# A recurrent attention layer with a feed-forward layer on one core: every fp32 TensorE product cut into two halves of 64 partitions, and the background products dealt anew

## The chip, the cores and the metric

The kernel runs on one core of one Trainium2 chip. The metric is the device time of one launch in microseconds (us), as the median of several runs. TensorE (PE, with its weight loads listed as PEld), VectorE (DVE), ScalarE (ACT), GpSimd (POOL) and SyncE (SP, which issues the transfers here) run side by side and wait for each other by semaphores.

## What is computed

One layer of 2048 tokens with 512 features. The first half is a recurrence over chunks of 16 tokens with a state matrix for each of 16 heads, the second a gated feed-forward network whose weights are rounded to fp8 values. Cut to what matters:

```python
q = silu(x @ Wq); k = l2norm(x @ Wk); v = x @ Wv; beta = sigmoid(x @ Wbeta) * 2
def step(S, inp):                      # one chunk of 16 tokens, all heads
    kh = einsum('bchd,bhde->bche', ki, S)
    kh_hat = (kh - mean(kh)) * rstd(kh)
    g = w * kh_hat + b - (vi - ki); gw = g * w
    v_new = (gw - mean(gw) - kh_hat * mean(gw * kh_hat)) * rstd
    A = tril(qi @ ki.T) * eta
    qh = qi @ S - A @ v_new
    o = qi + ln(qh)
    S = S - (ki * ei).T @ v_new
    return S, o
og = rmsnorm(o * sigmoid(x @ Wg1 @ Wg2)) * norm_w
x = x + layernorm(og @ Wo)
h = layernorm(x)
x = x + layernorm((silu(h @ q8(gate_w) * gs) * (h @ q8(up_w) * us)) @ q8(down_w) * ds)
```

## The kernel before

The tokens are cut into 16 tiles of 128, each tile into 8 chunks (`NC`, index `j`). One tile index `t` runs over all engines' programs; in step `t` the chunks of tile `t` go through the recurrence (`scan`), tile `t+1` is prepared (`prep`: normalised x turned, q, k, v, gate and beta products, the layouts that the recurrence reads), tile `t-1` is finished (`post`: gate, rms norm, the product with `Wo`), tile `t-2` gets its residual (`tail`), and the feed-forward network works on pairs of tiles (`PAIR`, 256 tokens) in six pieces `r` per pair, three in each step `t`. After tile 15 five more steps (`DRAIN`) finish the rest. `s` is `t % 2` and `h` is `t // 2`, so an even tile has `s == 0`.

Each engine has its own program, written out by hand in the same order of `t` and `j`; nothing reorders instructions, and semaphores (`Steps`, `Each`) tie the engines. In each chunk TensorE does, in this order:

- `read_state`: eight products with 64 columns of weights (L466 gives `kh`, L475 starts `qh`);
- background products, chosen by `j`;
- `write_state`: eight products (L489 is the update of the state, L496 adds `A @ v_new` from 64 rows of `ATB` and `VX`), waiting for `VX`, which VectorE makes from `kh` in the chain `bn` (L1226) to `vx` (L1262);
- more background products, until the next chunk's `read_state`, which waits for the new state `S` (VectorE, L1269).

Names in the rows: `SQ` is the state with the chunk's q; `BDk`, `BDq`, `BDkR` are block diagonal layouts of k and q; `xn_dv_rT`, `q_kn_th` are buffers with three uses one after the other; `bank` is any PSUM bank. `PA[0]` and `PA[1]` are the two banks through which all of the preparation goes, so its steps follow each other bank by bank: xnT, q, beta and g1, k, kT2, dT, cen, brow in the one; qT, v, kT1, gate, wo in the other.

An fp32 product stands as two records in the trace (so `x4` in the program is `x8` in the trace); a turn (`nc.tensor.transpose`, L393) and an fp32r product (feed-forward, L526 and L559) stand as one. The feed-forward products keep 128 columns of weights in fp32r before and after the change. `ffn_g` is 16 products of 256 columns, `ffn_u` is 8 for each `q`, `ffn_down(p, r, k)` is 4 products of 512 columns. A piece `r` is thus 32 products of 256 and 8 of 512 columns.

In the first four and a half steps the engines also round the feed-forward weights to fp8 (`exponent`, `magic`, `shift`, `quantize`), one unit per chunk: two activations on ScalarE, two or three operations on VectorE.

Of the kernel before, what the change touches and what calls it, by code (L numbers as in the profile page):

```python
# [14 lines left out]
P = 128  # L15
# [69 lines left out]
def build(nc, x, wq, wk, wv, wo, wbeta, wg1, wg2, norm_w, ln_w, ln_b, gate_w, up_w, down_w,  # L85
# [15 lines left out]
    with ctx:  # L101
# [8 lines left out]
        Wg1, Wb = sb("Wg1", KD * DG), sb("Wb", KD * H)  # L110
        Wg2 = sb("Wg2", D, rows=DG)
# [12 lines left out]
        g1T = sb("g1T", P, rows=DG)  # L124
# [57 lines left out]
        s_zero, s_eps = sem("s_zero"), sem("s_eps")  # L182
# [144 lines left out]
        def _(sp):  # L327
# [14 lines left out]
            for dst, src in ((Wg2, wg2), (nw, norm_w), (wR, ln_w), (bR, ln_b), (wF, ln_wf), (bF, ln_bf)):  # L342
                sp.dma_start(dst[:, :], src).then_inc(s_small, 16)
# [38 lines left out]
        def _(pe):  # L382
            mm = nc.tensor.matmul

            def proj(dst, W, n, blocks=range(KD)):
# [20 lines left out]
            def prep_beta(t):  # L406
                pe.wait_ge(*prep_v.at("kR", t))
                for k in range(KD):
                    ins = mm(PA[0][0:DG, 0:P], Wg1[:, k * DG:(k + 1) * DG], xnT[:, k * P:(k + 1) * P],  # L409
                             start=(k == 0), stop=(k == KD - 1))  # L410
                ins.then_inc(*prep_t.one("g1"))
                for k in range(KD):
                    for lo in range(2):
                        ins = mm(PA[0][lo * 64:(lo + 1) * 64, P:P + H], xnT[:, k * P + lo * 64:k * P + (lo + 1) * 64],
                                 Wb[:, k * H:(k + 1) * H], start=(k == 0), stop=(k == KD - 1), skip_group_check=True)
                ins.then_inc(*prep_t.one("beta"))

            def prep_k(t):
                pe.wait_ge(*prep_a.at("q", t))
# [8 lines left out]
            def prep_vv(t):  # L428
                pe.wait_ge(*prep_v.at("qR", t))
                proj(PA[1][:, :], Wv, D).then_inc(*prep_t.one("v"))  # L430
# [6 lines left out]
            def prep_dT(t):  # L437
                pe.wait_ge(*prep_a.at("beta", t))
                turn(PA[0], dv, prep_t.one("dT"))

            def prep_gate(t):
                pe.wait_ge(*prep_a.at("BDk", t))
                for m in range(4):
                    ins = mm(PA[1][:, m * P:(m + 1) * P], Wg2[:, m * P:(m + 1) * P], g1T[:, :], start=True, stop=True)  # L444
                ins.then_inc(*prep_t.one("gate"))

            def prep_cen(t):

                pe.wait_ge(*prep_a.at("rT", t))
                mm(PA[0][:, :], cst[:, C_CEN:C_CEN + P], rT[:, :], start=True, stop=True).then_inc(*prep_t.one("cen"))  # L450

            def prep_brow(t):
                pe.wait_ge(*prep_v.at("rR", t))
                mm(PA[0][:, 0:P], cst[:, C_REP:C_REP + P], bx[:, :], start=True, stop=True).then_inc(*prep_t.one("brow"))
# [24 lines left out]
            def write_state(n, j, s):  # L479
# [20 lines left out]
            def post_wo(n):  # L500
# [8 lines left out]
                for g in range(4):  # L509
                    ins = mm(PA[1][:, :], ogT[:, g * P:(g + 1) * P], Wo[:, g * D:(g + 1) * D], start=(g == 0), stop=(g == 3))  # L510
# [53 lines left out]
            def body(t, s, h):  # L564
# [3 lines left out]
                for j in range(NC):  # L568
# [1009 lines left out]
```

## Time and profile before

| | |
|---|---|
| median of 3 runs | 952.71 us (950.28 to 953.48) |
| the profiled execution | 949.95 us, of which its span is 948.2 us |
| PE busy | 854.5 us, 90% of the span |
| PEld, DVE, ACT, POOL busy | 615.3, 672.0, 502.7, 482.1 us |
| moved by DMA | 28.37 MB |

The profile's busy time of PE counts a product from its start to its modelled end, and products overlap; how long one takes from the engine's time is read from the distance between starts. "Granted clock" is the share of full speed that TensorE's throttle allows.

### The profile page before, as it was taken

The numbers are of one execution on the slowest core, as the hardware profiler recorded it, in microseconds if no ns is written. First come the engines' busy times: TensorE is split into PE (matmuls) and PEld (weight loads), VectorE is DVE, ScalarE is ACT, GpSimd is POOL, SyncE is SP. The second block draws the span as 40 slices with busy tenths as digits, with TensorE's granted clock in tenths as the row PEclk, the third lists the DMA queues.
The fourth block names the chain that finished last, engine by engine and source line by source line (L and its number), as shares of the span: only waits on it lengthen the run. The fifth ranks groups of instructions, "written<-read, shape, count | busy, mean of one in ns | idle before, by whom it ended". The sixth has DMA issues, their size and how long they took to land.

```text
span 948.2 us, 21272 instructions
## 1 busy us (share of the span) xinstructions
PE 854.5 (90%) x7480; PEld 615.3 (65%) x7480; DVE 672.0 (71%) x2691; ACT 502.7 (53%) x1314; POOL 482.1 (51%) x858
## 2 busy tenths in 40 slices
PE   6777676878989999999999999999999999979795
PEld 3445453545756676767767676767676767767694
DVE  2676877778777677777876778677777777767432
ACT  1657465555766555564646565555555464633222
POOL 5345546446555555555464646455564555446312
PEclk9775877679989999999999999999999999979998
DMA  7011121111110001000100001000100010001000
GB/s 255 23 46 45 34 67 35 35 56 46 57 34 1 25 1 45 3 23 2 46 1 24 2 9 39 24 2 2 46 1 24 2 45 2 2 1 46 0 24 22
DMA packets 16714, 28.37 MB, mean 30 GB/s; under 512 B 3520, under 2 KB 3520, under 8 KB 16608
## 3 DMA queue, kind: packets, MB, share of 16 engines
q1 hardware_dynamic: 16608, 27.02, 9.0%
q8 instruction: 59, 0.97, 0.4%
q14 instruction: 47, 0.39, 0.1%
HBM read 22.82 MB, written 4.19 MB: 28 GB/s over the span
## 4 chain that ended last, share of the span: by engine, by line
PE 73%; DVE 13%; POOL 7%; ACT 3%; issue 3%; DMA 1%; SPq 0%; POOLq 0%; DVEq 0%; ACTq 0%
PE bank L387 17%; PE bank L526 15%; PE bank L559 9%; PE bank L510 6%; PE bank L489 5%; PE bank L496 4%; PE bank L466 4%; PE bank L393 3%; POOL rho L972 2%; PE bank L475 2%; PE bank L450 2%; PE bank L444 2%; PE bank L409 2%; DVE work L1253 1%; DVE work L1257 1%
## 5 line engine op out<-in xcount | busy, mean ns | idle before, releaser
L972 POOL TENSOR_TENSOR rho<-sy,cst 128x2 f32<-128x2 f32 x128 | 89.8, 702 | 294.4 <-DVE sy L1226 294.4
L489 PEld LDWEIGHTS bank<-VX,BDkR 128*64 128x64 f32 x1024 | 43.4, 144 | 105.0 <-issue 60.0
L489 PE MATMUL bank<-VX,BDkR 128*64 128x64 f32 x1024 | 61.0, 243 | 52.2 <-DVE VX L1262 51.2
L1269 DVE TENSOR_TENSOR SQ<-SQ,bank 128x128 f32<-128x128 f32 x128 | 36.9, 288 | 99.0 <-PE bank L489 98.2
L782 ACT ACTIVATE qhR<-bank 128x64 f32<-128x64 f32 x128 | 28.5, 223 | 135.5 <-PE bank L496 131.9
L559 PE MATMUL bank<-DW,fh 128*128 128x512 f32 x192 | 88.4, 460 | 1.5 <-DVE fl L1336 1.5
L741 ACT ACTIVATE BDkR<-kR,cst 128x128 f32<-128x128 f32 x256 | 81.3, 395 | 0.0
L559 PE MATMUL bank<-DW,fl 128*128 128x512 f32 x192 | 76.7, 400 | 0.0
L1053 POOL TENSOR_TENSOR fl<-f,fh 128x512 fp32r<-128x512 f32 x32 | 45.4, 1418 | 52.0 <-ACT fh L680 31.4
L1248 DVE SCALAR_TENSOR_TENSOR work<-work,rho,rR 128x32 f32<-128x32 f32 x256 | 53.3, 249 | 25.8 <-POOL rho L972 25.3
L526 PE MATMUL bank<-xh,GW 128*128 128x256 f32 x384 | 66.7, 297 | 3.1 <-DVE xl L1319 2.8
L466 PEld LDWEIGHTS bank<-SQ,BDk 128*64 128x64 f32 x1024 | 43.7, 146 | 34.8 <-issue 29.4
L526 PE MATMUL bank<-xh,UW 128*128 128x256 f32 x384 | 65.5, 293 | 0.4 <-DVE f L1330 0.4
L387 PE MATMUL bank<-Wv,xnT 128*128 128x512 f32 x128 | 65.3, 656 | 0.0
L387 PE MATMUL bank<-Wq,xnT 128*128 128x512 f32 x128 | 64.8, 651 | 0.0
L510 PE MATMUL bank<-Wo,o 128*128 128x512 f32 x128 | 60.4, 615 | 2.9 <-DVE o L1301 2.9
L526 PE MATMUL bank<-xl,GW 128*128 128x256 f32 x384 | 62.9, 287 | 0.0
L387 PE MATMUL bank<-Wk,xnT 128*128 128x512 f32 x128 | 60.7, 618 | 1.4 <-DMA Wk<-in_wk 1.4
L466 PE MATMUL bank<-SQ,BDk 128*64 128x48 f32 x1024 | 59.4, 240 | 2.9 <-ACT SQ L773 0.9
L727 ACT ACTIVATE BDk<-bank 32x256 f32<-32x256 f32 x124 | 46.6, 376 | 28.9 <-PE bank L393 27.4
L773 ACT ACTIVATE SQ<-qT 128x64 f32<-128x64 f32 x128 | 32.4, 253 | 55.2 <-PE bank L466 54.8
L475 PE MATMUL bank<-SQ,BDq 128*64 128x32 f32 x1024 | 54.5, 230 | 7.7 <-ACT qhR L782 6.7
(161 smaller groups left out, 2228.8 us busy)
## 6 DMA issues: line engine op xcount, KB each, us to landing
xt<-in_x SPq DMA_DIRECT2D x16, 256.0 KB, 2.7
x<-in_x SPq DMA_DIRECT2D x16, 256.0 KB, 2.8
out<-x SPq DMA_DIRECT2D x16, 256.0 KB, 2.0
yb<-in_gate_w SPq DMA_DIRECT2D x12, 256.0 KB, 2.9
yb<-in_up_w SPq DMA_DIRECT2D x12, 256.0 KB, 2.7
yb<-in_down_w SPq DMA_DIRECT2D x12, 256.0 KB, 2.8
Wk<-in_wk SPq DMA_DIRECT2D x1, 1024.0 KB, 7.4
Wv<-in_wv SPq DMA_DIRECT2D x1, 1024.0 KB, 9.3
```

What stands on the lines that cost most here:

```text
L387: ins = mm(dst, xnT[:, k * P:(k + 1) * P], W[:, k * n:(k + 1) * n], start=(k == 0), stop=(k == KD - 1))
L466: ins = mm(KAv[gp * 64:(gp + 1) * 64, gh, 0:48], bdk(s)[:, gh * NC + j, gp, :], SQv[:, 2 * gh + gp, :], start=True, stop=True, skip_group_ ...
L475: ins = mm(QH[gp * 64:(gp + 1) * 64, gh * DH:(gh + 1) * DH], bdq[:, j // 4, 2 * gp + gh, j % 4, :], S[:, 2 * gh + gp, :], start=(gh == 0), ...
L489: ins = mm(dS[p, e], bdkr[:, gh, j % 4, p], VX[:, e], start=True, stop=True, skip_group_check=True)
L510: ins = mm(PA[1][:, :], ogT[:, g * P:(g + 1) * P], Wo[:, g * D:(g + 1) * D], start=(g == 0), stop=(g == 3))
L526: ins = mm(b[:, q * PAIR:(q + 1) * PAIR], W[:, k * I + m * P:k * I + (m + 1) * P], part[:, k * PAIR:(k + 1) * PAIR], start=(part is xh and ...
L559: ins = mm(Y[k][:, :], part[:, q * PAIR + k * P:q * PAIR + (k + 1) * P], DW[:, m * D:(m + 1) * D], start=(m == 0 and part is fh), stop=(m ...
L727: ins = fn(bdk(s)[q, :, gp, own(h)], PA[1][p:p + 32, 256 * a:256 * a + 256].rearrange("p (m c) -> p m c", c=CH), ACT.Copy)
L741: ins = fn(bdkr[:, :, place, h * DH:(h + 1) * DH], kR[:, :].rearrange("p (gh j e) -> p gh j e", gh=2, e=DH)[:, :, js], ACT.Identity, scale ...
L972: tt(dst, src, cst[:, C_NH:C_NH + n], ALU.pow).then_inc(*one)
L1053: tt(fl[:, :], f[:, :], fh[:, :].bitcast(F32), ALU.subtract).then_inc(*low_g.one("fl"))
L1248: stt(out=g2(g)[:, gh], in0=g2(u)[:, gh], scalar=rho[:, gh:gh + 1], in1=r_j[:, gh, :], op0=ALU.mult, op1=ALU.add).then_inc(*scan_v.one(f"g ...
```

## The change

Each fp32 product that had 128 columns of weights is issued as two products of 64 columns, one for partitions 0 to 63 of the output and one for 64 to 127, each with the same moving operand. The turns become ordinary fp32 products with the identity as moving operand, in halves too. The product with `Wg1` is written as two halves of 64 tokens with 64 columns of weights (32 of them `Wg1`, the rest whatever lies behind it in the joined tile `Wgb`), so ScalarE copies it out in two activations of 32x64 instead of one of 32x128; `Wg2` and `g1T` get 128 rows, the rest zeros, so that the gate product has 128 rows. L496 reads all 128 rows of `ATB` and `VX` instead of 64. With this, all of TensorE's fp32 products have 128 rows and 64 columns of weights.

The background is dealt anew. Feed-forward products stand only between `read_state` and `write_state`, in six places per tile (`j` of 0, 3, 6: gate and up product whole; `j` of 1, 5, 7: down product whole). Behind `write_state` stand only halved products: xnT at 0, beta and g1 at 1, qT at 2, the last quarter of v at 4, dT at 5, cen at 6, brow at 7. On ScalarE the copies follow: xnT moves behind `take_qh` of chunk 0, g1 and beta to chunk 1, rT to chunk 5 ahead of the BDk copies, whose second half moves to chunk 6. VectorE's and GpSimd's programs keep their order.

```diff
             def proj(dst, W, n, blocks=range(KD)):
                 for k in blocks:
-                    ins = mm(dst, xnT[:, k * P:(k + 1) * P], W[:, k * n:(k + 1) * n], start=(k == 0), stop=(k == KD - 1))
+                    for lo in HALVES:
+                        ins = mm(dst[lo, :], half(xnT, k, lo), W[:, k * n:(k + 1) * n],
+                                 start=(k == 0), stop=(k == KD - 1), skip_group_check=True)
...
                 for g in range(4):
-                    ins = nc.tensor.transpose(dst[:, g * P:(g + 1) * P], src[:, g * P:(g + 1) * P], ident)
+                    for lo in HALVES:
+                        ins = mm(dst[lo, g * P:(g + 1) * P], half(src, g, lo), ident, start=True, stop=True,
+                                 skip_group_check=True)
+                ins.then_inc(*one)
+
+            def gate_in(b):
+
+                for k in range(KD):
+                    for lo in HALVES:
+                        ins = mm(b[lo, 0:64], Wgb[:, k * DG:k * DG + 64], half(xnT, k, lo),
+                                 start=(k == 0), stop=(k == KD - 1), skip_group_check=True)
+                ins.then_inc(*prep_t.one("g1"))
...
             def prep_beta(t):
-                pe.wait_ge(*prep_v.at("kR", t))
...
+                pe.wait_ge(*prep_a.at("q", t))
+                gate_in(PA[0])
+                proj(PA[0][:, P:P + H], Wb, H).then_inc(*prep_t.one("beta"))
 
             def prep_k(t):
-                pe.wait_ge(*prep_a.at("q", t))
+                pe.wait_ge(*prep_a.at("beta", t))
...
-                        ins = mm(QH[p, gh * DH:(gh + 1) * DH], atb[p, gh, :], VX[p, v],
+
+                        ins = mm(QH[p, gh * DH:(gh + 1) * DH], atb[:, gh, :], VX[:, v],
                                  start=False, stop=True, skip_group_check=True)
...
-                    if j == 0:
-                        for p, r in half_done(t, s, h):
-                            ffn_down(p, r, 1)
-                        if prep:
-                            prep_xnT(t + 1)
-                        if 0 in ffn:
-                            ffn_g(*ffn[0])
-                            ffn_u(*ffn[0], 0)
+                    if j == 0 and 0 in ffn:
+                        ffn_g(*ffn[0])
+                        ffn_u(*ffn[0], 0)
+                        ffn_u(*ffn[0], 1)
...
                     if j == 6:
                         if 2 in ffn:
                             ffn_g(*ffn[2])
-                    if j == 6:
-                        if prep:
-                            prep_dT(t + 1)
-                        if 2 in ffn:
                             ffn_u(*ffn[2], 0)
                             ffn_u(*ffn[2], 1)
                         if prep:
                             prep_gate(t + 1)
...
# ScalarE
+            def take_g1(b):
+                fn(g1T[0:DG, 0:64], b[0:DG, 0:64], ACT.Copy)
+                copy(g1T[0:DG, 64:P], b[64:64 + DG, 0:64], prep_a.one("g1"))
...
                     if j == 0:
+                        if prep:
+                            prep_xnT(t + 1)
                         if 0 in ffn:
                             ffn_silu(*ffn[0])
                         if scan:
                             diag_k(t, 1)
-                    if j == 1 and tail and s:
-                        tail_xf(t - 2, s, h - 1)
+                    if j == 1:
+                        if prep:
+                            prep_g1(t + 1)
+                        if tail and s:
+                            tail_xf(t - 2, s, h - 1)
...
+                    if j == 5 and prep:
+                        prep_rT(t + 1)
+                        prep_BDk(t + 1, o, 0)
```

TensorE's program from chunk 0's `write_state` to chunk 1's q product in a steady even tile, before (an `x4` of L526 is one fp32r group of the up product):

```order
L489 MATMUL bank<-VX,BDkR 64x64 x4
L496 MATMUL bank<-VX,ATB 64x32 x4
L526 MATMUL bank<-xh,UW 128x256 x4
L526 MATMUL bank<-xl,UW 128x256 x4
L466 MATMUL bank<-SQ,BDk 64x48 x4
L475 MATMUL bank<-SQ,BDq 64x32 x4
L387 MATMUL bank<-Wq,xnT 128x512 x4
```

And the same place after the change, where L512 and L520 are `write_state`, L489 and L498 `read_state`, L400 the turn of xn and L392 the q product:

```order
L512 MATMUL bank<-VX,BDkR 64x64 x4
L520 MATMUL bank<-VX,ATB 64x32 x4
L400 MATMUL bank<-cst,xn_dv_rT 64x128 x8
L489 MATMUL bank<-SQ,BDk 64x48 x4
L498 MATMUL bank<-SQ,BDq 64x32 x4
L392 MATMUL bank<-Wq,xnT 64x512 x8
```

The turn of the normalised x, which stood ahead of chunk 0's gate product, now stands directly behind `write_state`, one `read_state` ahead of the q product that needs its copy.

TensorE's program from chunk 1's `write_state` to the k product in a steady odd tile, before (L393 turns the feed-forward input `xn` of a pair):

```order
L489 MATMUL bank<-VX,BDkR 64x64 x4
L496 MATMUL bank<-VX,ATB 64x32 x4
L559 MATMUL bank<-DW,fh 128x512
L559 MATMUL bank<-DW,fl 128x512
L559 MATMUL bank<-DW,fh 128x512
L559 MATMUL bank<-DW,fl 128x512
L466 MATMUL bank<-SQ,BDk 64x48 x4
L475 MATMUL bank<-SQ,BDq 64x32 x4
L393 MATMUL bank<-cst,xn 128x128 x8
L387 MATMUL bank<-Wk,xnT 128x512 x4
```

And after, where L408 and the first L392 are the products for g1 and beta:

```order
L512 MATMUL bank<-VX,BDkR 64x64 x4
L520 MATMUL bank<-VX,ATB 64x32 x4
L408 MATMUL bank<-xnT,Wgb 64x64 x8
L392 MATMUL bank<-Wgb,xnT 64x16 x8
L489 MATMUL bank<-SQ,BDk 64x48 x4
L498 MATMUL bank<-SQ,BDq 64x32 x4
L400 MATMUL bank<-cst,xn 64x128 x16
L392 MATMUL bank<-Wk,xnT 64x512 x8
```

The second half of the down product has gone from behind `write_state`, and the g1 and beta products have come there from chunk 5; the turn of the pair and the k product follow the next `read_state` as before.

ScalarE's program over chunks 5 and 6 of a steady tile, before (L773 prepares the next chunk's q, L727 is a half of the BDk copies, L782 takes `qh` out, L750 is rT, L756 th):

```order
L773 ACTIVATE SQ<-qT 128x4x16
L727 ACTIVATE BDk<-bank 32x16x16 x4
L782 ACTIVATE qhR<-bank 128x2x32
L680 ACTIVATE fh<-f 128x512
L680 ACTIVATE g1T<-bank 32x128
L701 ACTIVATE bt<-bank 128x16
L727 ACTIVATE BDk<-bank 32x16x16 x4
L773 ACTIVATE SQ<-qT 128x4x16
L750 ACTIVATE xn_dv_rT<-bank,wbF,wF 128x128 x4
L756 ACTIVATE q_kn_th<-bank 128x512
L782 ACTIVATE qhR<-bank 128x2x32
```

And after (L795, L749, L804, L772 and L778 are the same five):

```order
L795 ACTIVATE SQ<-qT 128x4x16
L697 ACTIVATE fh<-f 128x512
L804 ACTIVATE qhR<-bank 128x2x32
L772 ACTIVATE xn_dv_rT<-bank,wbF,wF 128x128 x4
L749 ACTIVATE BDk<-bank 32x16x16 x4
L795 ACTIVATE SQ<-qT 128x4x16
L749 ACTIVATE BDk<-bank 32x16x16 x4
L804 ACTIVATE qhR<-bank 128x2x32
L778 ACTIVATE q_kn_th<-bank 128x512
```

The g1 and beta copies have left, rT comes ahead of both halves of BDk, and both halves stand behind `take_qh` of chunk 5 instead of one on either side of it.

## Rows read from the trace of the kernel before

**Rows 1.** The page: TensorE's granted clock in 40 slices, in tenths

```profile
PEclk9775877679989999999999999999999999979998
```

**Rows 2.** Windows, tiles 3, 7, 8, 15: length; busy PE, PEld, DVE, ACT, POOL; clock

```profile
195.40:252.40 57.00, 46.50 (x422) 31.73 (x422) 45.06 (x172) 36.92 (x90) 32.12 (x51) 0.88 0.16 48
...
412.10:463.70 51.60, 50.84 (x473) 36.81 (x472) 39.79 (x166) 29.55 (x80) 28.52 (x55) 1.00 0.01 3
463.70:513.60 49.90, 49.90 (x465) 36.01 (x464) 37.38 (x158) 26.93 (x76) 26.35 (x47) 1.00 0.09 30
...
818.50:872.00 53.50, 45.06 (x435) 37.23 (x435) 39.27 (x164) 20.32 (x53) 26.61 (x54) 0.90 0.05 16
```

**Rows 3.** PE timeline, chunk 1 of tile 8: start us, length us, line, names, records

```profile
470.61 0.44 PE L466 MATMUL bank<-SQ,BDk 128*64 128x48 f32 x8
...
471.20 3.70 PE L387 MATMUL bank<-Wq,xnT 128*128 128x512 f32 x8
...
476.13 0.42 PE L496 MATMUL bank<-VX,ATB 64*64 64x32 f32 x8
476.49 0.50 PE L559 MATMUL bank<-DW,fh 128*128 128x512 f32 x1
...
477.61 0.44 PE L466 MATMUL bank<-SQ,BDk 128*64 128x48 f32 x8
```

**Rows 4.** PE timeline of tile 8: gate product, turns, g1, beta

```profile
484.78 0.63 PE L526 MATMUL bank<-xh,GW 128*128 128x256 f32 x4
485.24 0.63 PE L526 MATMUL bank<-xl,GW 128*128 128x256 f32 x4
...
496.34 1.03 PE L393 MATMUL bank<-cst,q_kn_th 128*128 128x128 f32 x8
497.13 0.72 PE L526 MATMUL bank<-xh,GW 128*128 128x256 f32 x4
...
499.91 1.06 PE L409 MATMUL bank<-xnT,Wg 128*32 128x128 f32 x8
500.90 0.65 PE L414 MATMUL bank<-Wb,xnT 128*64 128x16 f32 x16
501.38 0.42 PE L466 MATMUL bank<-SQ,BDk 128*64 128x48 f32 x8
```

**Rows 5.** DVE timeline of tile 9: start, length, line; waits in brackets

```profile
513.73 0.29 DVE L1207 TENSOR_TENSOR work<-bank,cst 128x128 f32<-128x128 f32 x1 [1.40 <-PE bank L454]
...
516.10 0.20 DVE L1226 BATCH_NORM_STATS2 sy<-bank 128x6 f32<-128x68 f32 x1
...
518.34 0.29 DVE L1262 TENSOR_TENSOR VX<-work,re 128x128 f32<-128x128 f32 x1
...
539.09 0.71 DVE L1171 STREAM_TRANSPOSE qR<-bank 128x512 f32<-128x512 f32 x1
539.72 0.65 DVE L1288 SCALAR_TENSOR_TENSOR o<-thR,o 128x512 f32<-128x512 f32 x1
```

**Rows 6.** PE timeline of tile 15: two `write_state` and two `read_state`

```profile
834.20 0.45 PE L489 MATMUL bank<-VX,BDkR 128*64 128x64 f32 x8 [1.98 <-DVE VX L1262]
...
835.12 0.44 PE L466 MATMUL bank<-SQ,BDk 128*64 128x48 f32 x8
...
842.62 0.44 PE L466 MATMUL bank<-SQ,BDk 128*64 128x48 f32 x8
...
845.81 0.45 PE L489 MATMUL bank<-VX,BDkR 128*64 128x64 f32 x8 [2.53 <-DVE VX L1262]
```

**Rows 7.** ACT groups of tiles 7 to 14: busy us, mean ns, idle before

```profile
L727 ACT ACTIVATE BDk<-bank 32x256 f32<-32x256 f32 x64 | 24.1, 376 | 16.4 <-PE bank L393 15.7
...
L750 ACT ACTIVATE xn_dv_rT<-bank,wbF,wF 128x128 f32<-128x128 f32 x32 | 12.1, 457 | 0.2
...
L804 ACT ACTIVATE xn<-x,nb_f,rs_f 128x512 f32<-128x512 f32 x8 | 6.5, 816 | 7.7 <-POOL nb_f L981 7.6
...
L680 ACT ACTIVATE xnT<-bank 128x512 f32<-128x512 f32 x8 | 4.7, 582 | 0.0
```

More of the change, by code:

```diff
@@ L392, in turn, with gate_out, fixed @@
                 for g in range(4):
-                    ins = nc.tensor.transpose(dst[:, g * P:(g + 1) * P], src[:, g * P:(g + 1) * P], ident)
+                    for lo in HALVES:
[8 more added lines that the diff above has]
+                ins.then_inc(*prep_t.one("g1"))
+            def gate_out(b):
+                for m in range(4):
+                    for lo in HALVES:
+                        ins = mm(b[lo, m * P:(m + 1) * P], half(Wg2, m, lo), g1T[:, :], start=True, stop=True,
+                                 skip_group_check=True)
+                ins.then_inc(*prep_t.one("gate"))
+            def fixed(dst, c, src, one):
+                for lo in HALVES:
+                    ins = mm(dst[lo, :], cst[:, c + lo.start:c + lo.stop], src, start=True, stop=True,
+                             skip_group_check=True)
                 ins.then_inc(*one)
@@ L442, in prep_gate @@
                 pe.wait_ge(*prep_a.at("BDk", t))
-                for m in range(4):
-                    ins = mm(PA[1][:, m * P:(m + 1) * P], Wg2[:, m * P:(m + 1) * P], g1T[:, :], start=True, stop=True)
-                ins.then_inc(*prep_t.one("gate"))
+                gate_out(PA[1])
             def prep_cen(t):
                 pe.wait_ge(*prep_a.at("rT", t))
-                mm(PA[0][:, :], cst[:, C_CEN:C_CEN + P], rT[:, :], start=True, stop=True).then_inc(*prep_t.one("cen"))
+                fixed(PA[0][:, :], C_CEN, rT[:, :], prep_t.one("cen"))
             def prep_brow(t):
                 pe.wait_ge(*prep_v.at("rR", t))
-                mm(PA[0][:, 0:P], cst[:, C_REP:C_REP + P], bx[:, :], start=True, stop=True).then_inc(*prep_t.one("brow"))
+                fixed(PA[0][:, 0:P], C_REP, bx[:, :], prep_t.one("brow"))
             def read_state(n, j, s):
@@ L509, in post_wo @@
                 for g in range(4):
-                    ins = mm(PA[1][:, :], ogT[:, g * P:(g + 1) * P], Wo[:, g * D:(g + 1) * D], start=(g == 0), stop=(g == 3))
+                    for lo in HALVES:
+                        ins = mm(PA[1][lo, :], half(ogT, g, lo), Wo[:, g * D:(g + 1) * D],
+                                 start=(g == 0), stop=(g == 3), skip_group_check=True)
                 ins.then_inc(*tail_t.one("wo"))
@@ L644, in prologue @@
                 pe.wait_ge(s_early, 16 * 2)
-                for k in range(KD):
-                    ins = mm(Y[0][0:DG, 0:P], Wg1[:, k * DG:(k + 1) * DG], xnT[:, k * P:(k + 1) * P],
-                             start=(k == 0), stop=(k == KD - 1))
-                ins.then_inc(*prep_t.one("g1"))
+                gate_in(Y[0])
                 proj(Y[0][:, P:P + H], Wb, H).then_inc(*prep_t.one("beta"))
@@ L660, in prologue @@
                 pe.wait_ge(*prep_v.at("bx", 0))
-                mm(Y[0][:, 0:P], cst[:, C_REP:C_REP + P], bx[:, :], start=True, stop=True).then_inc(*prep_t.one("brow"))
+                fixed(Y[0][:, 0:P], C_REP, bx[:, :], prep_t.one("brow"))
                 pe.wait_ge(*prep_a.at("rT", 0))
-                mm(Y[1][:, :], cst[:, C_CEN:C_CEN + P], rT[:, :], start=True, stop=True).then_inc(*prep_t.one("cen"))
+                fixed(Y[1][:, :], C_CEN, rT[:, :], prep_t.one("cen"))
                 pe.wait_ge(*prep_a.at("q", 0))
@@ L666, in prologue @@
                 pe.wait_ge(s_small, 16 * 6)
-                for m in range(4):
-                    ins = mm(U4[:, m * P:(m + 1) * P], Wg2[:, m * P:(m + 1) * P], g1T[:, :], start=True, stop=True)
-                ins.then_inc(*prep_t.one("gate"))
+                pe.wait_ge(s_pad, 4)
+                gate_out(U4)
                 pe.wait_ge(s_half, 1)
@@ L697, in prep_g1 @@
                     act.wait_ge(*prep_t.at("gate", t - 1))
-                copy(g1T[:, :], PA[0][0:DG, 0:P], prep_a.one("g1"))
+                take_g1(PA[0])
                 if begun(t - 1):
@@ L946, in prologue @@
                 act.wait_ge(*prep_t.at("beta", 0))
[L947 removed]
+                take_g1(Y[0])
                 fn(bt[:, :], Y[0][:, P:P + H], ACT.Tanh, scale=0.5).then_inc(*prep_a.one("beta"))
```

102 lines of the change are left out of this document (47 added, 55 removed).

## The prediction

> **What bounds the kernel now.** I read three kinds of view in this order. First the busy time by tile, for where each engine binds: in the steady tiles (5 to 14) PE has no idle time worth the name (50.84 of 51.60 us in an odd tile, 49.90 of 49.90 in an even one) at full clock, while the next engine, DVE, is busy 37 to 40 us [rows 2]. In the first five tiles it is not so: tile 3 takes 57.00 us, and PE was busy for 46.50 of them even at a mean granted clock of 0.88 (windows that start at 195.40 us) [rows 2], and the page's clock line shows 5 to 8 tenths in most slices up to 240 us [rows 1]. There DVE and ACT also round weights, and the chain through them sets much of the time. Second, PE's timeline, for what a chunk is made of. Third, DVE's and ACT's rows, for what PE will wait for once it is quicker.
>
> **Switches, the cost that the change takes away.** Chunk 1 of tile 8 lasts from 470.61 to 477.61, 7.00 us [rows 3]. What its products need by themselves: beta's 16 records, of 64 columns of weights each, follow each other in 0.48 us though one alone lasts about 0.2, so two run side by side and such a pair takes 0.06 us; the eight pairs of `read_state` take 0.47 and those of `write_state` 0.47 [rows 4]. The q product is eight records in 3.70 us, of which the last one's length is 0.6 and 0.1 a late start of the second, so 0.43 each and 3.43 in all [rows 3]. Four gate records of 256 columns take 0.46 us, so one of 256 is 0.117 and one of 512 twice that, 0.235; two groups of four of these in the chunk are 1.88 [rows 4]. The sum is 6.25 us, and 0.75 us are left: the price of five changes of the array's shape (64 columns to 128, back, 128 rows to 64 at L496, then 128 again, and back). One visit to 128 columns costs 0.30 to 0.33 of it: L559's four records take 1.12 us instead of 0.94 and start 0.36 after L496's, which need 0.23 [rows 3].
>
> Before, a tile has 8 such chunks, so 6.0 us of switches. After, only six feed-forward places visit 128 columns: 6 x 0.33 = 2.0 us. **Gain 4.0 us per tile.**
>
> **What the halves cost.** No row shows two halves with 512 moving columns. Below: two halves run side by side at 16 moving columns [rows 4] and at 48 and 64, where eight records are over in 0.44 and 0.45 us [rows 6], and if they do so at 512, q, k, v, wo and cen cost what they cost now, 0.43 us per pair. That is the lower bound. An upper one: if they ran one behind the other, 3.43 us more for each of four products in a tile. Between them stands a shared read rate: an fp32r record takes 0.117 us for 256 columns, 0.457 ns per column, while an fp32 one takes 0.84 ns per column, so two fp32 streams want 0.42 ns per column, less than the quickest seen; at 0.457 a pair of 512 takes 0.47 us instead of 0.43. I take 0.43, since the pairs start together in every row of this shape. The Trainium skill ("TensorE: Matmul & The Clock Gate", the part on packing small matmuls) gives 2.38 times for three column tiles at 512 columns, without a shared limit; by it a pair would cost one record and some 4 ns, and no run here shows it yet.
>
> A turn now is four records in about 0.40 us (eight take 0.79) [rows 4]. As an fp32 product it has two records per half of 128 columns, each about 0.108, so 0.86 us per turn: **+0.43**, five times a tile and twice more per pair of tiles, **+2.6 us per tile**. The lower bound is nothing, if the records were as cheap as transposes; the upper 0.94 per turn, at the shared rate. The Trainium skill ("TensorEngine Tiling (Array Packing)", the section on feature incompatibilities) says that column tiling excludes the fp32 transpose mode, which is why these turns can't stay as they are. The g1 product goes from 0.87 us plus its switch to beta (0.99) to eight pairs of 0.06: **-0.5**. The gate product, cen, brow and L496 keep their price.
>
> PE alone: -4.0 + 2.6 - 0.5 = **-1.9 us per tile**, 48.9 instead of 50.75.
>
> **What the new order adds in waits.** I went through the chunks of a steady tile and took for each the later of PE's own end and what it waits for. The recurrence: `bn` to `VX` ready is 2.54 us (516.10 to 518.63) [rows 5]; with nothing between, `read_state` to `write_state` takes 3.19 us (842.62 to 845.81, PE idle for 2.53 of it), so `bn` starts at the earliest some 0.5 us in, and `write_state` to the next `read_state` takes 0.92 (834.20 to 835.12), of which I give S about 0.8 [rows 6]. Five places come out late:
> - Chunk 0. VectorE first does the work behind brow (em at 513.73 to `bn` at 516.10, 2.37 us) [rows 5]. Brow ends 0.9 us after chunk 7's `write_state`, so `VX` comes 5.8 us after it. PE needs 0.93 + 0.47 + 3.76 (gate and up) + 0.33 = 5.49. Wait 0.3.
> - Chunk 1. xnT is turned behind chunk 0's `write_state` (0.47 + 0.86, and about 0.2 until seen), its copy takes 0.58 [rows 7], so q starts 2.12 after it where PE could at 1.81. Wait 0.3.
> - Chunk 2. The g1 and beta copies (three small activations now; an estimate of 0.45, from the 0.376 of a BDk copy of 32 rows and 256 columns) [rows 7] follow beta's product, and the k product waits for them: about 0.2 in an even tile. In an odd one `tail_xf` (0.82) [rows 7] is queued behind them on ACT, and the turn of the pair waits for it: 0.9. Mean 0.55.
> - Chunk 4. Behind chunk 3's `write_state` nothing is left on PE, and VectorE has S (0.8), then qR and og to do, 1.28 us (539.09 to 540.37) [rows 5], so `bn` starts 2.05 us after `write_state` and `VX` is ready at 4.6; PE has only 0.93 + 0.47 + 2.58 (three quarters of v) = 4.0. Wait 0.6.
> - Chunk 6. ACT does rT (4 x 0.46, less overlap 1.5) and both halves of BDk (8 x 0.376, 3.0) [rows 7] from 1.6 us after chunk 5's `write_state`: done at 6.2 at the earliest, and the gate product waits for it where PE is ready at 5.77. Wait 0.4.
>
> The sum is 2.2 us per tile, against a gain of 1.9: **+0.3 to +0.5 us per tile**, 102.4 us for two tiles where 101.5 were. Over the ten steady tiles: **+4 us**. Of the moved ACT work the rest is hidden: the copy of xnT used to stand ahead of `take_qh` 0 and ACT waits there now as before.
>
> First five tiles: the ACT order of chunks 5 and 6 costs them up to 2 us more each (two activations of rounding lie in the same queue ahead of BDk), and freed switches, g1 and beta out of chunk 5, and cen no longer late for rT give 2 to 3 us back in the tiles without feed-forward work. I take **0**, with 5 us either way. Tile 15 has no preparation, so most switches simply go (8 x 0.75 - 6 x 0.33 = 4.0), and the recurrence's own floor of 0.92 + 3.19 us per chunk [rows 6] takes back about as much as PE's idle time before gave: **-4**, from 53.5 us of step [rows 2]. The drain behind it is feed-forward work in the same order but for half a down product: **-1**. The prologue's five turns: **+1**.
>
> Sum: +4 + 0 - 4 - 1 + 1 = **0 us** on the profiled execution's 949.95. That execution is 2.8 us under the median of the runs shown, so the forecast is 952.7, and I say **952**.
>
> **The rivals.**
> - The shared rate (slower). Price: 34 pairs of 512 and 58 pairs of 128 columns per tile at 0.04 and 0.01 us, 1.9 us, of which chunk 4's 0.2 and half of the first five tiles are hidden: about 17 us, so **968**. For it: the 0.457 ns per column that fp32r never beats [rows 4], and that a pair of 64 columns of weights takes 0.06 us, 128 columns at just this rate. Against it: 64 moving columns are no slower than 16. It decides from 0.45 us per pair on.
> - The waits do not come (faster). The five places are estimates of 0.2 to 0.9 us out of distances of 4 to 8; if ACT and VectorE are each some 0.4 us quicker than I put them, steady tiles take PE's 48.9 us: -1.9 x 10, **937** with the same ends, 943 if half of them go. For it: DVE is busy only 37 to 40 us of 50 [rows 2].
> - ACT becomes the bound of chunk 6 in the first five tiles and the clock stays low there (slower): 5 x 2 us, **962**.
> - Halves run one behind the other: 14 us per tile, over 1100. Against it stand all pairs in the rows.
>
> **How the numbers follow.** A difference of 0.3%, 2.9 us, is about what a measurement of this kernel can tell from none. The forecast case (946 to 959) has 0.42, and in it faster, same and slower have 0.10, 0.20 and 0.12. The shared rate has 0.26, ACT in the first tiles 0.09, both slower (0.02 of them small enough to be the same); fewer waits 0.20, faster but for 0.02; the serial halves 0.03. That gives faster 0.28, same 0.24, slower 0.48. To hold eight times in ten the range takes in the shared rate and part of the fewer waits: 940 to 972.
>
> **What would show it.** In the changed profile: two records of 64 columns and 512 moving starting within some 10 ns and the next pair 0.43 us later (0.47 for the rival, 0.86 for the serial one); a turn of 16 records in 0.86 us; a chunk without feed-forward work and without the 0.12 and 0.18 us around L559; steady tiles of 50 and 52.4 us; PE idle at chunk 0's and chunk 4's `write_state` (for `VX`), before q (for xnT), before the pair's turn (for xf) and before the gate product (for BDk). The prediction is wrong if steady tiles stay under 50 us, since then the waits are mis-sized, or above 52.5, since then the pairs are.

## The result: 2.0% slower, just above the range

The changed kernel takes 972.64 us (median of 4 runs, 971.45 to 973.48), the kernel before in the same comparison 953.1 (4 runs). The ratio is 1.0202 [1.0166, 1.0238]. The forecast was 952, with a range up to 972: the time lies just above the range and on the side that had 0.48. The profiled execution took 972.77 us with a span of 971.0, 22.8 more than the span before.

The totals, the clock line and the chain that ended last (the page follows it back from the last instruction, at each step to what released it), from the page of the kernel after:

```profile
span 971.0 us, 25277 instructions
...
PE 834.4 (86%) x9472; PEld 603.9 (62%) x9472; DVE 671.1 (69%) x2695; ACT 503.7 (52%) x1330; POOL 479.7 (49%) x858
...
PEclk9885888779999999999999999999999999989998
...
PE 58%; DVE 16%; ACT 12%; POOL 7%; issue 5%; DMA 1%; POOLq 0%; DVEq 0%; ACTq 0%
```

And the chain of the kernel before:

```profile
PE 73%; DVE 13%; POOL 7%; ACT 3%; issue 3%; DMA 1%; SPq 0%; POOLq 0%; DVEq 0%; ACTq 0%
```

PE has 20 us less to do in a span that is 23 us longer, so it is now idle for some 40 us more. DVE, ACT and POOL have as much work as before, to within 3 us. The chain names the engine that has gained most on the path: ACT has 12% of it, where before it had 3%, and PE has 58% for 73%. The clock line is no worse than in [rows 1].

Windows of the kernel after: the first four tiles; tile 5 (odd) and tile 6 (even), steady; tile 15 (columns as in [rows 2]):

```profile
31.20:262.90 231.70, 161.43 (x1913) 107.67 (x1913) 162.84 (x648) 138.11 (x345) 112.72 (x182) 0.82 0.14 42
323.40:376.70 53.30, 50.36 (x610) 36.78 (x611) 39.61 (x167) 29.44 (x81) 28.55 (x55) 1.00 0.01 4
376.70:427.20 50.50, 48.53 (x578) 34.94 (x579) 37.18 (x159) 27.01 (x77) 26.35 (x47) 1.00 0.10 31
843.10:887.60 44.50, 37.51 (x416) 30.68 (x417) 34.58 (x154) 17.10 (x48) 22.80 (x47) 0.88 0.01 2
```

The first column after the window is its length. Measured from one tile's first `read_state` to the next, the 22.8 us split like this (rounding leaves 0.1; behind PE's last product some 9 us more follow in both kernels):

| part | before | after | difference | forecast |
|---|---|---|---|---|
| prologue | 29.4 | 31.2 | +1.8 | +1 |
| tiles 0 to 4 | 281.2 | 292.2 | +11.0 | 0 |
| tiles 5 to 14 (two tiles: 101.6 and 103.9; forecast 102.4) | 507.9 | 519.7 | +11.8 | +4 |
| tile 15 to its last `write_state` | 45.8 | 44.3 | -1.5 | -4 |
| drain, to PE's last product | 74.7 | 74.5 | -0.2 | -1 |

The timeline of PE in tile 6 shows each step of the forecast. Chunk 0's `write_state` to the q product, the k product of chunk 1, the turn behind it, the `read_state` behind chunk 3's and the `write_state` of chunk 4, and chunk 6's gate product:

```profile
380.63 0.63 PE L552 MATMUL bank<-xl,UW 128*128 128x256 f32 x4
381.61 0.45 PE L512 MATMUL bank<-VX,BDkR 128*64 128x64 f32 x8 [0.35 <-DVE VX L1284]
381.86 0.41 PE L520 MATMUL bank<-VX,ATB 128*64 128x32 f32 x8
382.06 1.10 PE L400 MATMUL bank<-cst,xn_dv_rT 128*64 128x128 f32 x16
...
383.19 0.42 PE L498 MATMUL bank<-SQ,BDq 128*64 128x32 f32 x8
383.86 3.65 PE L392 MATMUL bank<-Wq,xnT 128*64 128x512 f32 x16 [0.25 <-ACT xnT L697]
...
391.18 0.39 PE L498 MATMUL bank<-SQ,BDq 128*64 128x32 f32 x8
391.84 3.65 PE L392 MATMUL bank<-Wk,xnT 128*64 128x512 f32 x16 [0.27 <-ACT bt L723]
...
395.55 0.38 PE L520 MATMUL bank<-VX,ATB 128*64 128x32 f32 x8
395.76 1.08 PE L400 MATMUL bank<-cst,q_kn_th 128*64 128x128 f32 x16
396.66 0.39 PE L489 MATMUL bank<-SQ,BDk 128*64 128x48 f32 x8
...
402.07 0.44 PE L489 MATMUL bank<-SQ,BDk 128*64 128x48 f32 x8 [0.28 <-DVE SQ L1291]
...
405.73 0.45 PE L512 MATMUL bank<-VX,BDkR 128*64 128x64 f32 x8 [0.33 <-DVE VX L1284]
...
416.82 0.62 PE L552 MATMUL bank<-xl,UW 128*128 128x256 f32 x4
417.92 1.09 PE L415 MATMUL bank<-g1T,Wg 128*64 128x128 f32 x16 [0.47 <-ACT BDk L749]
```

Read for the price of the products first. The q product's 16 records are over in 3.65 us, where eight took 3.70 in [rows 3], so two halves with 512 moving columns run side by side, at 0.43 us per pair. The turn takes 0.90 us, from 395.76 to the next `read_state` at 396.66. No step like the 0.36 of L559 in [rows 3] lies between `write_state` and what follows it: 0.20 to 0.21 us in each place.

Then read the waits. `VX` is late at chunk 0 and chunk 4, xnT at the q product, beta's copy at the k product, BDk at the gate product, all at the places of the forecast. The bracket gives the idle time by modelled ends; the whole loss is the distance to the start that would have been. From the last fp32r group of four to the 64-column product behind it, the starts lie 0.56 us apart where nothing is late (chunk 3 of tile 7). Here they lie 0.98 apart at chunk 0 and 1.10 at the gate product, so 0.42 and 0.54 are lost.

The same place of tile 5, an odd tile, on PE and on ACT:

```profile
337.98 0.39 PE L498 MATMUL bank<-SQ,BDq 128*64 128x32 f32 x8
339.47 1.97 PE L400 MATMUL bank<-cst,xn 128*64 128x128 f32 x32 [1.11 <-ACT xn L826]
```

```profile
337.01 0.22 ACT L804 ACTIVATE qhR<-bank 128x64 f32<-128x64 f32 x1 [2.04 <-PE bank L520]
337.93 0.21 ACT L713 ACTIVATE g1T<-bank 32x64 f32<-32x64 f32 x1 [0.70 <-PE bank L392]
338.16 0.22 ACT L697 ACTIVATE g1T<-bank 32x64 f32<-32x64 f32 x1
338.40 0.18 ACT L723 ACTIVATE bt<-bank 128x16 f32<-128x16 f32 x1
338.61 0.81 ACT L826 ACTIVATE xn<-x,nb_f,rs_f 128x512 f32<-128x512 f32 x1
```

ACT is idle for 0.70 us because the g1 copy, which is next in its queue, waits for beta's product, while xn (the input of the pair's turn) waits for nothing and stands behind it. PE then waits for xn: the turn starts 1.49 us after the group ahead of it, where the starts would lie some 0.2 apart, so about 1.3 us are lost.

ACT in tile 3, chunks 5 and 6, where the weights are still being rounded (L854 and L856):

```profile
247.50 1.51 ACT L772 ACTIVATE xn_dv_rT<-bank,wbF,wF 128x128 f32<-128x128 f32 x4 [0.99 <-PE bank L400]
248.88 1.52 ACT L749 ACTIVATE BDk<-bank 32x256 f32<-32x256 f32 x4
250.41 0.26 ACT L795 ACTIVATE SQ<-qT 128x64 f32<-128x64 f32 x1
250.58 0.71 ACT L854 ACTIVATE x<-x,epses 128x512 f32<-128x512 f32 x1
251.32 0.73 ACT L856 ACTIVATE x<-x,epses 128x512 f32<-128x512 f32 x1
252.07 1.53 ACT L749 ACTIVATE BDk<-bank 32x256 f32<-32x256 f32 x4
```

From 247.50 to 253.60 there is no gap: ACT bounds this chunk. In tiles 0 to 2 the same wait of the gate product is longer; over the first four tiles it is 17.7 us, the longest 5.8, and the kernel before has none (us in total, times, longest; the kernel after, then the kernel of the experiment below with one half of BDk ahead of rT):

```profile
PE bank L415 <- ACT BDk L749: 17.7, 4, 5.8
PE bank L415 <- ACT BDk L749: 15.3, 4, 4.8
```

PE in the same tile, the pair's turn with the k product behind it, and the gate product:

```profile
217.93 3.68 PE L400 MATMUL bank<-cst,xn 128*64 128x128 f32 x32 [0.75 <-ACT xn L826]
221.40 4.45 PE L392 MATMUL bank<-Wk,xnT 128*64 128x512 f32 x16
...
253.65 1.09 PE L415 MATMUL bank<-g1T,Wg 128*64 128x128 f32 x16 [0.46 <-ACT BDk L749]
```

The gate product starts as BDk is done. It doesn't need rT (L772) or the rounding, which stand ahead of BDk.

### The profile page after: what moved, and what is told of

It is laid out like the page before. It is cut to its first block, busy times and chain, and to the rows that moved or that the text cites. A ratio compares the mean times of both kernels' runs of the same rounds, so it can differ in the third digit from the quotient of the medians.

```text
span 971.0 us, 25277 instructions
## 1 busy us (share of the span) xinstructions
PE 834.4 (86%) x9472; PEld 603.9 (62%) x9472; DVE 671.1 (69%) x2695; ACT 503.7 (52%) x1330; POOL 479.7 (49%) x858
## 4 chain that ended last, share of the span: by engine, by line
PE 58%; DVE 16%; ACT 12%; POOL 7%; issue 5%; DMA 1%; POOLq 0%; DVEq 0%; ACTq 0%
PE bank L392 13%; PE bank L585 10%; PE bank L400 8%; PE bank L552 8%; PE bank L535 6%; PE bank L512 5%; ACT BDk L749 4%; POOL rho L994 3%; PE bank L421 2%; PE bank L520 2%; PE bank L415 2%; ACT xn_dv_rT L772 2%; DVE work L1275 2%; DVE f L1352 1%; DVE work L1279 1%
## 5 line engine op out<-in xcount | busy, mean ns | idle before, releaser
L804 ACT ACTIVATE qhR<-bank 128x64 f32<-128x64 f32 x128 | 28.4, 222 | 172.7 <-PE bank L520 172.2
L512 PEld LDWEIGHTS bank<-VX,BDkR 128*64 128x64 f32 x1024 | 46.6, 144 | 100.5 <-issue 68.9
L512 PE MATMUL bank<-VX,BDkR 128*64 128x64 f32 x1024 | 58.5, 237 | 58.4 <-DVE VX L1284 55.9
L585 PE MATMUL bank<-DW,fh 128*128 128x512 f32 x192 | 82.0, 427 | 1.5 <-DVE fl L1358 1.5
L1075 POOL TENSOR_TENSOR fl<-f,fh 128x512 fp32r<-128x512 f32 x32 | 45.6, 1424 | 51.9 <-ACT fh L697 31.2
L489 PEld LDWEIGHTS bank<-SQ,BDk 128*64 128x64 f32 x1024 | 51.2, 147 | 31.9 <-issue 31.9
L392 PE MATMUL bank<-Wv,xnT 128*64 128x512 f32 x256 | 67.6, 650 | 0.0
L392 PE MATMUL bank<-Wk,xnT 128*64 128x512 f32 x256 | 61.7, 626 | 3.1 <-ACT bt L723 2.4
L392 PE MATMUL bank<-Wq,xnT 128*64 128x512 f32 x256 | 61.0, 619 | 2.7 <-ACT xnT L697 2.7
L552 PE MATMUL bank<-xh,UW 128*128 128x256 f32 x384 | 60.9, 281 | 2.4 <-DVE f L1352 2.4
L489 PE MATMUL bank<-SQ,BDk 128*64 128x48 f32 x1024 | 56.4, 231 | 7.2 <-DVE SQ L1291 4.9
L697 ACT ACTIVATE fh<-f 128x512 fp32r<-128x512 f32 x48 | 30.1, 628 | 60.9 <-PE bank L585 48.9
L552 PE MATMUL bank<-xl,UW 128*128 128x256 f32 x384 | 60.9, 281 | 0.0
L498 PE MATMUL bank<-SQ,BDq 128*64 128x32 f32 x1024 | 55.6, 228 | 6.2 <-ACT qhR L804 5.0
L535 PE MATMUL bank<-Wo,o 128*64 128x512 f32 x256 | 58.3, 597 | 1.8 <-DVE o L1323 1.8
```

Source lines behind the costliest of these rows:

```text
L392: ins = mm(dst[lo, :], half(xnT, k, lo), W[:, k * n:(k + 1) * n], start=(k == 0), stop=(k == KD - 1), skip_group_check=True)
L489: ins = mm(KAv[gp * 64:(gp + 1) * 64, gh, 0:48], bdk(s)[:, gh * NC + j, gp, :], SQv[:, 2 * gh + gp, :], start=True, stop=True, skip_group_ ...
L498: ins = mm(QH[gp * 64:(gp + 1) * 64, gh * DH:(gh + 1) * DH], bdq[:, j // 4, 2 * gp + gh, j % 4, :], S[:, 2 * gh + gp, :], start=(gh == 0), ...
L512: ins = mm(dS[p, e], bdkr[:, gh, j % 4, p], VX[:, e], start=True, stop=True, skip_group_check=True)
L535: ins = mm(PA[1][lo, :], half(ogT, g, lo), Wo[:, g * D:(g + 1) * D], start=(g == 0), stop=(g == 3), skip_group_check=True)
L552: ins = mm(b[:, q * PAIR:(q + 1) * PAIR], W[:, k * I + m * P:k * I + (m + 1) * P], part[:, k * PAIR:(k + 1) * PAIR], start=(part is xh and ...
```

## Experiments

The first job asked which half of the change costs the time. Its kernel before took 950.97 us. The kernel before was measured anew in each job, at 950.93 to 954.49 us, so times of different jobs can be some 3 us off against each other.

**Halves in the old order.** The kernel before with every fp32 product in halves (turns and g1 too) and L496 over 128 rows, the order left alone:

```diff
-                    ins = mm(dst, xnT[:, k * P:(k + 1) * P], W[:, k * n:(k + 1) * n], ...)
+                    for lo in HALVES:
+                        ins = mm(dst[lo, :], half(xnT, k, lo), W[:, k * n:(k + 1) * n], ...)
...
-                    ins = nc.tensor.transpose(dst[:, g * P:(g + 1) * P], src[:, g * P:(g + 1) * P], ident)
+                    for lo in HALVES:
+                        ins = mm(dst[lo, g * P:(g + 1) * P], half(src, g, lo), ident, ...)
```

> The halves alone, in the order of before. Theory O (the new order's waits make the change slower, the halves pay for themselves in switches): within 0.5% of the kernel before, 950 to 957 us. Twelve visits to 128 columns per tile instead of eight chunks of five switches give back 2.0 us per tile, g1 0.5, the turns as products take 2.6. Theory H (the halves themselves are what costs): 965 us or more, most of the 20 us that the whole change costs.

Measured: 944.21 us, 0.9919 [0.9892, 0.9946], below the range of either theory. The halves with L496 over 128 rows are a gain of 7 us. Steady tiles lose 0.65 us each (52.7 and 50.1), the first four win 14 us (208.90 for 223.0).

**The new order with full width.** The kernel after with products of 128 columns, transposes, and 64 rows in L520; order and copies as changed:

```diff
-                    for lo in HALVES:
-                        ins = mm(dst[lo, g * P:(g + 1) * P], half(src, g, lo), ident, ...)
+                    ins = nc.tensor.transpose(dst[:, g * P:(g + 1) * P], src[:, g * P:(g + 1) * P], ident)
```

> The new order alone, with the products and turns as they were before. Theory O: slower than the changed kernel or about like it, 972 to 985 us, since the new waits are all there, and the switches are not saved (PE's own 50.8 us per tile plus some 2 us of waits). Theory H: like before, 950 to 957 us.

Measured: 990.29 us, 1.0403 [1.0371, 1.0435], slower than theory O had it and far from theory H. With the two kernels of the case this makes a square ("halves" is all of the change's shapes, L496 over 128 rows too): old order 951 (full) and 944 (halves), new order 990 and 972.6. The order costs 28 us with halves and 39 without; the halves pay 18 us in the order made for them and 7 in the old one. So the change loses by its order.

**L496 alone over 128 rows**, in the kernel before:

```diff
-                        ins = mm(QH[p, gh * DH:(gh + 1) * DH], atb[p, gh, :], VX[p, v],
+                        ins = mm(QH[p, gh * DH:(gh + 1) * DH], atb[:, gh, :], VX[:, v],
```

> Before with one line of the change: L496 over 128 rows instead of 64. Both theories: the step from L489 to L496 loses its change of shape, 0.1 us in each of 128 chunks, of which the 80 chunks of the steady tiles are paid by PE: 8 to 12 us faster, about 942 us. If a change of rows costs nothing, no change.

Measured: 938.96 us, 0.986 [0.9825, 0.9895], as expected. The steady chunks are some 0.145 us shorter each but for chunk 3, which is not shorter; a steady tile gains 1.0. This one line, taken out of the change, is worth 12 us: the price of going from 128 rows to 64 and back in each chunk. It also splits the experiment with the halves in the old order: L496 gives 12 us, and the halved products and turns, put on top of it, lose 5 of them (938.96 and 944.21).

**Two swaps in ACT's order**, in the kernel after: xn of the pair ahead of g1 and beta, and the first half of BDk ahead of rT:

```diff
                     if j == 1:
-                        if prep:
-                            prep_g1(t + 1)
                         if tail and s:
                             tail_xf(t - 2, s, h - 1)
+                        if prep:
+                            prep_g1(t + 1)
...
                     if j == 5 and prep:
-                        prep_rT(t + 1)
                         prep_BDk(t + 1, o, 0)
+                        prep_rT(t + 1)
```

> The changed kernel with two swaps on ScalarE: tail_xf ahead of the g1 copies in chunk 1, and the first half of BDk ahead of rT in chunk 5. Theory O: the pair's turn waits about 0.9 us less in seven odd tiles (6 us) and the gate product 0.5 us less in 15 tiles (7 us): 957 to 962 us. Theory H: no change from the changed kernel, 972 us.

Measured: 951.1 us, 0.9992 [0.9976, 1.0009]: 21.5 us come back and the kernel is even with the one before. Steady tiles take 51.5 and 50.0, the first four 221.0 instead of 231.7. Waits of PE over nine steady tiles (us in total, times, longest), first of the kernel after, then of this one:

```profile
PE bank L512 <- DVE VX L1284: 6.9, 18, 0.7
PE bank L400 <- ACT xn L826: 4.4, 4, 1.1
PE bank L415 <- ACT BDk L749: 4.1, 9, 0.5
PE bank L489 <- DVE SQ L1291: 2.5, 9, 0.3
PE bank L392 <- ACT xnT L697: 2.2, 9, 0.2
PE bank L392 <- ACT bt L723: 1.3, 5, 0.3
```

```profile
PE bank L512 <- DVE VX L1284: 6.8, 18, 0.7
PE bank L489 <- DVE SQ L1291: 2.5, 9, 0.3
PE bank L392 <- ACT xnT L697: 2.2, 9, 0.2
PE bank L392 <- ACT bt L723: 1.3, 5, 0.3
```

The two waits that ACT's order made are gone and the other four stand as they were. The expectation (957 to 962) gave the swaps too little: steady tiles win 11.8 us, and the first four win 10.7. Against the old order with the same products (944.21) the new order now costs 7 us instead of 28.

The second job took the pieces apart (before: 954.49 us).

**One swap at a time.** Only xn ahead of g1, then only BDk ahead of rT, in the kernel after:

```diff
+                        if tail and s:
+                            tail_xf(t - 2, s, h - 1)
                         if prep:
                             prep_g1(t + 1)
-                        if tail and s:
-                            tail_xf(t - 2, s, h - 1)
```

> The changed kernel with only tail_xf ahead of the g1 copies in chunk 1. The two swaps together gave 21 us. If they add up: this one the 1.3 us of chunk 2 in seven odd tiles, 9 us, and 3 to 4 more in tile 3, where the wait let the clock fall: 960 us.

```diff
                     if j == 5 and prep:
-                        prep_rT(t + 1)
                         prep_BDk(t + 1, o, 0)
+                        prep_rT(t + 1)
```

> The changed kernel with only the first half of BDk ahead of rT in chunk 5. 0.5 us in chunk 6 of the ten steady tiles and about 1 us in each of the first five: 10 us, 962 us. If the swaps interact (the clock of the first tiles), the two single gains fall short of 21 us.

Measured, in this order: 964.5 us, 1.012 [1.009, 1.015], and 958.02 us, 1.0048 [1.0017, 1.0079]: 8.1 and 14.6 us better than the kernel after. Of the first, 6.5 us lie in the steady tiles (1.3 in each odd one) and 2.6 in the first four. Together that is 22.7, about the 21.5 of both swaps at once. Of the second, 5 us lie in the steady tiles and 10.3 in the first four (221.4 for 231.7).

**Turns as products, alone.** In the kernel before, the turns as fp32 products of full width:

```diff
-                    ins = nc.tensor.transpose(dst[:, g * P:(g + 1) * P], src[:, g * P:(g + 1) * P], ident)
+                    ins = mm(dst[:, g * P:(g + 1) * P], src[:, g * P:(g + 1) * P], ident, start=True, stop=True)
```

> Before with the turns alone as fp32 products of 128 columns, no halves. Steady tiles: 0.43 us more per turn, six turns per tile on average, so 2.6 us per tile and some 26 us in ten. First four tiles (223.0 us at a mean granted clock of 0.77 before, 208.9 at 0.88 with all halves in the old order): theory P (turns as ordinary products keep the clock up): clock 0.85 or more and those tiles no longer than before, together 962 to 970 us. Theory N (the halved shape or the saved switches do it): clock stays near 0.77, tiles longer, 975 to 985 us.

Measured: 972.98 us, 1.0209 [1.017, 1.0247]. Steady tiles take 54.2 and 52.2, 2.45 more each, over six turns 0.41 per turn. Neither theory had the whole: in the profiled execution the ten steady tiles alone give 24.1 us, while the first four win 1.6 (221.4 for 223.0, at a granted clock of 0.82 for 0.77).

**Halves without the turns.** The old order, every fp32 product in halves but the turns as transposes of full width:

```diff
-                    for lo in HALVES:
-                        ins = mm(dst[lo, g * P:(g + 1) * P], half(src, g, lo), ident, ...)
+                    ins = nc.tensor.transpose(dst[:, g * P:(g + 1) * P], src[:, g * P:(g + 1) * P], ident)
```

> Old order, all products halved as in the first experiment, but the turns stay transposes of 128 columns. Steady: saves 2.6 us per tile of turns, but each turn is again a visit to 128 columns where no feed-forward product stands beside it (four places in a tile, 1.3 us), so 1 us per tile under the run with halved turns. First four tiles: theory P, clock back near 0.77 and some 10 us longer: 943 to 948 us. Theory N, clock stays near 0.88: 930 to 936 us.

Measured: 915.8 us, 0.9612 [0.9581, 0.9644], better than either theory had it: 39 us under the kernel before in the same job, 28 under the one with halved turns. Steady tiles take 49.9 and 47.6, which is 26 us less in ten than with halved turns. The expectation had put that at 10, having charged 1.3 us per tile for visits to 128 columns. PE's timeline in a steady tile, a turn that stands alone behind `write_state`:

```profile
461.88 0.41 PE L517 MATMUL bank<-VX,ATB 128*64 128x32 f32 x8
462.22 0.66 PE L402 MATMUL bank<-cst,q_kn_th 128*128 128x128 f32 x4
462.80 0.44 PE L487 MATMUL bank<-SQ,BDk 128*64 128x48 f32 x8
```

A turn that stands alone between 64-column products costs 0.92 us from 461.88 to 462.80, of which L517 has 0.2, so 0.7 with both switches; a halved one costs 0.90 (above). Where a turn has fp32r neighbours, as half of them have in the old order, it costs about the 0.4 of [rows 4].

The third job had the best of both orders (before: 950.93 us).

**The new order at its best.** The kernel after with both swaps and with transposes:

```diff
-                    for lo in HALVES:
-                        ins = mm(dst[lo, g * P:(g + 1) * P], half(src, g, lo), ident, ...)
+                    ins = nc.tensor.transpose(dst[:, g * P:(g + 1) * P], src[:, g * P:(g + 1) * P], ident)
```

> The changed kernel with both ScalarE swaps and with the turns kept as transposes of 128 columns. The turns give back 0.43 us each, 2.6 per tile, and cost some 1.1 us per tile in visits to 128 columns where they stand alone behind write_state: about 1.2 us per tile under the run with the two swaps, 935 to 940 us. If the new order were as good as the old one once ScalarE is put right, it would reach the old order's 916 us; I expect it to stay some 20 us above.

Measured: 941.2 us, 0.9898 [0.9868, 0.9928], a little above what was expected and 25 to 27 us above the old order with the same products (by medians and by ratios). Steady tiles are 10.4 us of that (498.4 for 488.0), the first four 12.8 (224.3 for 211.5). The waits of PE in steady tiles (340 to 780 us), of this kernel and then for `VX` alone of the old order with the same products:

```profile
PE bank L510 <- DVE VX L1282: 13.6, 27, 1.0
```

```profile
PE bank L510 <- DVE VX L1285: 7.0, 18, 0.6
```

Part of what the shorter turns give up, PE now waits for `VX`: 27 times, where the old order waits 18 times. That is 6.6 us of the steady tiles' 10.4. Which part of the order costs the rest, and the 12.8 of the first four, no run shows.

**Halved turns in the first tiles only**, in the old order (`wide_turn` is off while `t < 4`):

```diff
+                    if wide_turn[0]:
+                        ins = nc.tensor.transpose(dst[:, g * P:(g + 1) * P], src[:, g * P:(g + 1) * P], ident)
+                        continue
+                    for lo in HALVES:
+                        ins = mm(dst[lo, g * P:(g + 1) * P], half(src, g, lo), ident, ...)
```

> Old order, halves, turns as transposes from the fifth step on and as halved products in the first four steps. If halved turns hold the clock up there (0.88 against 0.80) and this is worth what the two runs' first four tiles differ by, 2.5 us: 913 us, clock of the first four tiles 0.87 or more. If the difference came from elsewhere: 916 us.

Measured: 914.23 us, 0.9611 [0.9587, 0.9635], between the 913 and the 916 of the expectation. The time can't be told from that of the kernel with transposes throughout. The clock can. The first four tiles, of the kernel with transposes and of this one (the third value from the end is the granted clock):

```profile
29.20:240.60 211.40, 155.02 (x1644) 99.67 (x1646) 163.51 (x648) 138.07 (x345) 114.66 (x182) 0.80 0.16 46
```

```profile
29.50:239.20 209.70, 154.37 (x1908) 99.04 (x1910) 162.97 (x648) 137.52 (x345) 114.50 (x182) 0.87 0.17 47
```

## Why the prediction was right about the products and wrong about the waits

**Switches and halves: right.** The pair of 512 columns is 0.43 us as taken, its two records starting 7 ns apart, so the rival of the shared rate falls, and the serial one. The Trainium skill ("TensorE: Matmul & The Clock Gate", the part on packing small matmuls) puts the span of such a pack at one matmul and about 4 ns for each further tile; the rows here agree at two tiles and 512 columns. That the shared rate's 968 lies nearest to the measured time is luck: nothing of its mechanism came, and the sign "above 52.5, since then the pairs are" mis-sized would have misled, since odd tiles take 53.3 through waits alone. A turn was put at 0.86 and takes 0.90; the prediction's 0.43 more per turn should have been 0.46 by its own 0.86 and 0.40.

**The five waits: right in place, too small.** Each of the five stands in the trace behind the producer that was named. By distances of starts in tiles 6 and 7 they cost 0.42 and 0.54 us at chunk 0 (forecast 0.3), 0.4 twice at the q product (0.3), 0.4 and 1.3 in chunk 2 (0.2 and 0.9), and 0.54 twice at the gate product (0.4); chunk 4 has the forecast's length of 4.6. In chunk 2 the estimate of 0.45 us for the g1 and beta copies failed: they take 0.68 (337.93 to 338.61), since three small activations cost about 0.23 each. Two of the prices are shown by experiment: xn ahead of g1 shortens chunk 2 of an odd tile from 8.40 to 7.10, BDk ahead of rT shortens chunk 6 from 7.36 to 6.84 on the mean. Over two tiles the waits are 1.4 us more than forecast, and twelve turns at 0.04 more are 0.5. The forecast's own terms add up to 102.0 (101.5 - 3.8 + 4.3), which with these gives the measured 103.9. Five pairs of tiles make this the +7.8 beyond the forecast's +4.

**The first five tiles: the step that failed.** It read "I take **0**, with 5 us either way"; measured is +11.0. The case in which "ACT becomes the bound of chunk 6 in the first five tiles" was a rival with a chance of 0.09 and a price of 5 x 2 us. It came: chunk 6 (from one `write_state` to the next) is longer by 1.6, 3.1, 1.6, 2.7 and 0.9 us in tiles 0 to 4, 9.9 in all. Moving one half of BDk ahead of rT takes 4.6 of these 9.9 back. The rest stays, since ACT is still late there by up to 4.8 us; that it is late by its amount of work, and how much of this another order could save, is read from the trace and not shown by a run. The gains that were to pay for chunk 6 came in part only (-4.2 in the other chunks), because tile 3 also lost 5.3 us in chunk 2. There the pair's turn starts late for xn (0.75 us idle) and then takes 3.47 us between starts (217.93 to 221.40) where the one in tile 5 takes 1.80: the granted clock was 0.50 from 217.9 to 221.4, the lower level of 1.2 GHz, and 0.71 over the whole chunk. With one or both of the swaps this chunk is 2.2 to 3.8 us shorter, and with BDk ahead of rT, alone or with the other swap, its clock is 1.00, as in the kernel before. The rival's other half, that the clock stays low, was wrong for the stage as a mean: it rose from 0.77 to 0.82. But the same products had 0.88 in the old order, and have 0.88 with BDk ahead of rT, so ACT's order held it down too.

**Tile 15: -1.5 instead of -4.** The forecast let PE's idle time pay for the recurrence's floor; how much of it each chunk takes was not followed up by an experiment, and stays open. The rival in which the waits don't come was also mis-added: with -19 in place of +4 for the steady tiles, and "the same ends", its time is 930 and not 937. The prologue (+1.8 for +1) and the drain (-0.2 for -1) are small misses of the same sign. The misses add up: 7.8 + 11.0 + 2.5 + 0.8 + 0.8 = 22.9, the 22.8 us but for rounding, since the forecast's terms sum to 0.

**What the forecast did not see** is that the order at two places of ACT's queue decides the case: with both swaps the kernel is even with the one before. Both late copies were named in the working ("`tail_xf` (0.82) is queued behind them on ACT", "ACT does rT and both halves of BDk"), but as prices, and the swap of each with its neighbour costs nothing that the runs can find. The other thing is the turns. On top of L496's 12 us the halved products are worth 23 us in the old order (938.96 and 915.8), and turning the transposes into products gives 28 away again.

## What to carry to other kernels

Split a change into its shapes and its order, and price each alone: here the shapes paid 7 to 18 us, the order cost 28 to 39, and the best kernels of the study (915.8 and 914.2 us, 0.961) take the shapes but keep all or most turns as transposes, and leave the order alone. When work moves into another engine's in-order queue, ask of each instruction that the bounding engine waits for what stands ahead of it without need; do so in the tiles with the most other work in that queue, not only in the steady ones. A forecast made from steady tiles needs its own sum for the stage that has another bound.

## What the runs showed of the hardware that was not expected

- A single change of rows is dear: 64 rows in one group of four small products (eight records) cost 0.145 us in seven of eight chunks, 12 us in the kernel. The Trainium skill ("TensorEngine Tiling (Array Packing)", the section on tiling modes) says that TensorE drains when the tiling mode changes. The runs agree in that every change costs time: 0.145 us here, and 0.30 to 0.33 for a visit to 128 columns [rows 3]. What TensorE does in that time they don't show.
- Turns as products raise the granted clock over the first four tiles, where PE is not full. It is 0.77 with transposes and 0.82 with products (old order, full width), and 0.80 and 0.87 (old order, halves); each pair is one edit apart. A product also keeps PE at work for longer than a transpose, so the runs don't show what it is about the products that does it. What the higher clock is worth in time was under what these runs can tell (914.23 against 915.8 us).
